# Deep experts: the inversion of the root for the tile two ahead stands behind the eviction of the fourth expert instead of the third

### What does this kernel compute?

```python
for e in range(E):                       # E = 8
    h = jax.nn.gelu(xf @ W1[e] + b1[e], approximate=False)
    out = out + w_dense[:, e:e + 1] * (h @ W2[e] + b2[e])
```

### Which lines change?

```diff
             act_at = {(0, 3): "bend", (1, 2): "square", (2, 1): "rows", (3, 1): "copy"}
-            dve_at = {-1: "rank", 0: "weigh", 1: "center", 2: "invert"}
+            dve_at = {-1: "rank", 0: "weigh", 1: "center", 3: "invert"}
```

### What did one profiled run look like?

One profiled execution on the slowest core, in us unless ns is written; L12 is line 12 of the kernel. 1 busy time (PEld: TensorE's weight loads), 2 busy tenths in 40 slices (PEclk: granted clock), 3 DMA queues, 4 the chain that ended last, 5 costly groups with the idle time before them and its releaser, 6 DMA issues. The chain is left out here.

```text
span 1832.8 us, 50315 instructions
## 1 busy us (share of the span) xinstructions
PE 1647.4 (90%) x20792; PEld 754.9 (41%) x20792; DVE 930.5 (51%) x2087; ACT 881.5 (48%) x1200; POOL 519.2 (28%) x692
## 2 busy tenths in 40 slices
PE   7988999998999799899788887799999886899998
PEld 3553333334333233333677772333333432333332
DVE  3465444434676465430466664544442488545442
ACT  3225555554555345544445446355555600455554
POOL 0001232320000254600566661132232164222323
PEclk8799999998999799899899998899999898999999
DMA  6004233220000576347244312233242220232422
GB/s 252 12 12 88 54 66 75 50 60 19 12 1 35 114 156 124 68 189 285 65 136 138 101 64 104 47 64 77 49 92 47 23 23 14 63 70 55 103 54 65
DMA packets 88050, 143.25 MB, mean 78 GB/s; under 512 B 35257, under 2 KB 53817, under 8 KB 87825
## 3 DMA queue, kind: packets, MB, share of 16 engines
q1 hardware_dynamic: 87952, 142.02, 30.5%
HBM read 106.07 MB, written 25.44 MB: 72 GB/s over the span
## 5 line engine op out<-in xcount | busy, mean ns | idle before, releaser
L1247 ACT ACTIVATE ARENA<-PS,W 128x1024 f32<-128x1024 f32 x384 | 408.5, 1110 | 344.1 <-PE PS L1169 237.6
L1079 POOL TENSOR_TENSOR ARENA<-ARENA 128x512 f32<-128x512 f32 x168 | 213.1, 1269 | 724.7 <-DVE ARENA L1369 724.7
L1169 PE MATMUL PS<-ARENA,W 128*64 128x512 f32 x1536 | 350.8, 598 | 21.7 <-DVE ARENA L1369 21.7
L1146 PE MATMUL PS<-ARENA,W 64*128 64x512 f32 x1536 | 360.4, 607 | 4.1 <-DVE ARENA L1284 1.9
L1369 DVE SCALAR_TENSOR_TENSOR ARENA<-PS,W,ARENA 128x512 f32<-128x512 f32 x192 | 144.1, 750 | 327.5 <-PE PS L1169 311.9
L1169 PEld LDWEIGHTS PS<-ARENA,W 128*64 128x64 f32 x1536 | 101.8, 136 | 261.0 <-issue 218.7
L1146 PEld LDWEIGHTS PS<-ARENA,W 64*128 64x128 f32 x1536 | 140.2, 187 | 166.6 <-issue 108.7
L591 POOL TENSOR_TENSOR ARENA<-ARENA 128x512 f32<-128x512 f32 x56 | 71.0, 1268 | 281.5 <-DVE ARENA L924 279.9
L2354 PE MATMUL PS<-ARENA 32*32 32x32 f32 x8448 | 105.3, 197 | 5.1 <-issue 4.7
L762 ACT ACTIVATE ARENA<-PS,W 128x1024 f32<-128x1024 f32 x64 | 68.0, 1110 | 72.7 <-PE PS L665 72.7
L2586 PE MATMUL PS<-ARENA,W 128*128 (+1 forms) x144 | 74.7, 663 | 27.9 <-DVE ARENA L2696 26.5
(11 more groups left out here) (245 smaller groups left out, 2261.8 us busy)
## 6 DMA issues: line engine op xcount, KB each, us to landing
ARENA<-scratch_g SPq DMA_DIRECT2D x64, 768.0 KB, 11.8
ARENA<-scratch_g SPq DMA_DIRECT2D x64, 256.0 KB, 5.8
W<-w_dram SPq DMA_DIRECT2D x1, 7307.5 KB, 26.0
ARENA<-XN SPq DMA_DIRECT2D x12, 512.0 KB, 4.4
ARENA<-XN SPq DMA_DIRECT2D x16, 256.0 KB, 10.7
scratch_x<-ARENA SPq DMA_DIRECT2D x8, 512.0 KB, 3.7
scratch_b<-ARENA SPq DMA_DIRECT2D x8, 512.0 KB, 4.0
scratch_z<-ARENA SPq DMA_DIRECT2D x8, 512.0 KB, 4.0
```

What stands on the lines that cost most here:

```text
L1079: nc.gpsimd.tensor_tensor(SUM[:, k, :], SUM[:, k, :], TMP[:, e % 2, :], ALU.add)\
L1146: last = mm(PS[:, (u % UPS) * R + r, :], w(layer + "_w1", b * 128, (b + 1) * 128, half(r)), XS[half(r), t % 2, :], start=True, stop=True)
L1169: last = mm(PS[half(r), out_of(e), :], w(layer + "_w2", b * C, (b + 1) * C), H[:, u % HS, r * T:(r + 1) * T], start=part == 0, stop=part = ...
L1247: f(H[:, u % HS, :], PS[:, at:at + R, :].rearrange("p a b -> p (a b)"), ACT.Gelu, bias=w(layer + "_b1", b, b + 1)).then_inc(e_gelu.sem, 1)
```

### What were the times without the change?

| what | value |
|---|---|
| median of 3 runs | 1827.55 us (1826.87 to 1831.09) |
| the profiled execution's own time | 1835.05 us |
| its span, first to last instruction | 1832.8 us |
| mean granted TensorE clock | 0.948 of full |
| TensorE matmul busy | 1647.4 us, 90% of the span |
| VectorE, ScalarE, GpSimd busy | 51%, 48%, 28% of the span |
| deep experts, L0 / L2 / L3 | about 137 to 408, 1165 to 1435 and 1560 to 1830 us |

### Faster or slower?

The kernel now needs 1.2% less time.

| | before | changed |
|---|---|---|
| median | 1831.09 us (13 runs, 1817.53 to 1842.93) | 1808.84 us (13 runs, 1798.92 to 1818.37) |
| ratio | 1 | 0.9875, 95% interval 0.9854 to 0.9896 |
| profiled execution, own time and span | 1835.05 and 1832.8 us | 1798.92 and 1796.7 us |
| matmuls waiting for evictions at L1169 | 21.7 us in 21 waits | 2.6 us in 3 waits |

The change made the kernel faster by 1.25%, with an interval of 1.0 to 1.5%. The forecast of 19.2 us less is a ratio of 0.9895 to 1831.09, which lies just inside the interval. The forecast time of 1808.4 us is 0.4 us from the measured median; how much of that is luck is said further down. The runs of either kernel scatter by 20 to 25 us, much more than the three shown at first, so the medians can't say more than this; the traces can.

What follows compares the result with a forecast made beforehand. TensorE, busy for 90% of the span, bounds the kernel, with VectorE late for it at e4. Waits of 4.66 + 4.57 + 9.93 = 19.16 us go: 1827.55 - 19.2 = 1808.4 us, range 1805.5 to 1813.3.

Steps and rivals of the forecast that it cites:

- the waits at e4: First six tiles of L0, L2, L3: TensorE idles at e4 because invert delays e3's eviction; 19.16 us in 18 waits.
- That nothing else stands behind e4's wait: At e4's first matmul, nothing else it waits for is late, as in L3's seventh tile, so the whole wait goes.
- case (c): Rival at e4: it waits for something ready together with e3's bank, so the change does nothing; 1827.6 us, chance 0.05.
- case (a): Rival in L3: the hold is longer or interleaves badly, "back" waits, L3's gain is halved; 1813.3 us, chance 0.04.
- The size of the gain: Waits at e4 in L0, L2 and L3: 4.66 + 4.57 + 9.93 = 19.16 us less, three of 0.85 us staying.
- The hold by GpSimd's add: GpSimd's add of e3 delays invert's first TENSOR_SCALAR on VectorE by 0.65 us per invert, hidden in all layers.
- Case (b): Rival: the port lock costs 0.65 us in all 18 tiles, with no slack; 1820.1 us, chance 0.03.
- The slack in front of "back": Between e4's eviction and "back" on TensorE: 0.6 us spare in L3, 1.5 us in L0 and L2, after the hold.
- Case (d): Rival: invert grows and e4's eviction is late for "back"; slower from 2.3 us of growth, 1849 us, chance 0.02.

Runs made afterwards that it cites:

- The two halves of the change: Against the kernel before, invert moved behind e3's eviction only in L3 (1819.88 us, ratio 0.9926), or only in L0 and L2 (1819.60 us, ratio 0.9928).
- L3 alone: Against the kernel before, invert moved behind e3's eviction in L3 only, L0 and L2 keeping the old order: 1819.88 us, ratio 0.9926.
- early squares: Against the kernel before, with its VectorE order kept, ScalarE makes the squares one Gelu earlier: 1823.20 us, ratio 0.9961.

### Why was the prediction right?

- **The cause of the waits at e4** was read rightly: eighteen waits, 19.16 us, went; three of 0.85 stayed, 2.6 us in the view of waits. The two halves of the change show it layer by layer.
- **That nothing else stands behind e4's wait** was taken from the seventh tile. It held in every tile, and case (c) is out; so is case (a), since no steady tile has a wait at "back".
- **The size of the gain** was taken as the idle time in the view, 19.16 us. The tiles became shorter by 20.5 us, 0.07 us more each; the sum left that out.
- **The hold by GpSimd's add** was priced at 0.65 us from one meeting in the involution and measured 0.66 (0.83 less 0.17). The trace agrees with the rule of the Trainium skill, SBUF — State Buffer, "SBUF: two separate sides", an exclusive lock for a whole instruction: the held instruction ends 0.03 us after the add does (1690.90 and 1690.87), and without the add there is no hold. Case (b), its price with no slack, is out: with the add moved away the layers were no shorter, so the hold was covered.
- **The slack in front of "back"** was put at 0.6 us in L3. It is 0.5: e4's eviction started at 2.32 us after e4, not 2.22, mostly because e3's eviction started 3.64 us ahead of e4 and not 3.73. Four Newton steps found its edge, eight went 2.6 us over it.
- **Case (d)**, slower from 2.3 us of growth on, was right in its mechanism: with 3.0 to 3.2 us of growth the steady tiles lost more than the old waits had cost.
- **The median** came out at 22 us less rather than 19, and that the forecast time is 0.4 us from the measured one is luck: over 13 runs the median of before lies 3.5 us above the one of the three runs that the forecast was taken off, the difference is 3.1 us larger than forecast, and the two offset each other. Of the 3.1 us, 1.3 are the 0.07 us in each of 18 tiles; most of the rest fits the clock. Every run has a mean granted clock on record, from which its time at half clock follows, and the run's time goes with it (correlation 0.84 in 32 runs of before, 0.92 in the 13 of the changed kernel). A fit of both with one slope, 0.37 us for each us at half clock, leaves 20.4 us between the kernels (18.5 to 22.3), which agrees with the 20.5 us of the 18 tiles in the traces. This is an estimate from runs as they fell; no run set the clock by itself.

### What carries over to other kernels?

When a hand-written order hangs preparation behind an eviction, ask of each eviction what it frees and when that is wanted: here one eviction was late by 0.8 to 1.7 us and the next had 0.5 to 1.5 us to spare, so moving 14 to 17 instructions by one place took nearly all of the stage's idle time away. Work the slack of the new place out in the same way as the wait of the old one, with what runs beside it on GpSimd, because one place further cost 5% here. And compare stretches of the traces where the medians of a kernel scatter by more than the change.

### What did the runs show of the hardware?

**A wait has a second price when it is long.** Idle times of TensorE of 0.76 to 1.66 us (before) and of 2.63 us (eight Newton steps) left the granted clock at 1.00 in the deep layers. Each of the 18 idle times of 3.71 to 4.03 us (invert behind e4) brought it to 0.50: in 15 before work had started again, in 3 after it, and in all it stayed there until some 5 us into the work. That cost 1.7 to 2.7 us in a tile, 43 us over the layers, and more than half as much as the waits themselves. No run has an idle time between 2.63 and 3.71 us in these layers.

**A small VectorE instruction can be held for as long as GpSimd's add has left to run.** A TENSOR_SCALAR of 128x8, 0.17 us alone, took 0.83 us beside an add of 1.27 us and ended 0.03 us after it; with the add moved away it took 0.17 again.

**The clock in the attention differs between executions of the same code.** In the stretch of 31 to 60 us the granted clock was 0.50 in the profile of before and 1.00 in that of the changed kernel and with GpSimd's add moved; in the other runs it lay between: 0.71 in L3 alone, 0.59 with early squares, 0.53 with four Newton steps. Ahead of it TensorE waits for a DMA, for 3.63 us before and 2.17 after, but the length of that wait doesn't sort them: with early squares it was 2.02 us, and the clock fell. Over the ten profiles the time up to L0's first down-multiplication goes with this clock: 139.2 and 140.9 us in the two where it stayed full, 145.6 to 155.6 in the other eight. What decides it stays open.
